# A four-layer graph network on one core: norms by groups, one-hots made before the first tables, layer 2 fed from memory, both directions of layer 3 in one table stage

### What is the reference?

```python
# x: 6250 x 128; src, dst: 106250 edges sorted by dst
h = relu(layernorm(x)); x = x + L0(h)   # two rounds of attention over edges:
    #   xt = h @ W; a = leaky_relu(xt[row] @ att1 + et[col] @ att2)
    #   softmax of a over edges with equal col; eout = segment_sum(.. * xt[row], col)
    #   nout = segment_sum(.. * eout[col], row); h = tanh(layernorm(nout + bias) + h)
h = relu(layernorm(x)); x = x + L1(h)   # msg = relu([h[row], h[col]] @ mW1 + mb1) @ mW2 + mb2
    #   agg = segment_sum(msg, col); relu(relu([h, agg] @ uW1 + ub1) @ uW2 + ub2)
h = relu(layernorm(x)); x = x + L2(h)   # se, de = (h @ W_src + b_src)[src], (h @ W_dst + b_dst)[dst]
    #   t = gelu(gelu(se @ W1a + de @ W1b + b1) @ W2 + b2) @ W3 + b3
    #   gate = sigmoid(gelu(se @ Wg1a + de @ Wg1b + bg1) @ Wg2 + bg2)
    #   segment_sum(gate * layernorm(t), dst) @ W_out + b_out
h = relu(layernorm(x)); x = x + 0.5 * gat(h, W1, src, dst) + 0.5 * gat(h, W2, dst, src)
    #   gat: hW = h @ W, 4 heads; softmax of leaky_relu(e_src[src] + e_dst[dst]) per dst;
    #   segment_sum(hW[src] * att, dst) + b
```

### Which lines change?

The norm's statistics (moments_ve) and its scaling (scale_ve) are parted, and ACT normalises a group of blocks just ahead of that group's transposes, behind the meeting instead of ahead of it. Sweep k moves ahead of the first norm and tables. Sweep b makes its transposes as bf16 products and uses the stored form three times instead of an fp32 copy. Sweep d reads the one-hots of order 0 from memory (384 KB a turn, in two transfers) instead of making and transposing them, its POOL raises eight variances to -0.5 every second turn instead of four every turn, and its last steps lie one turn later. Layer 3 computes the tables of both directions in one stage, stores them group by group in two tables, and goes from the first e to the second with a meeting of four engines (POOL is not in it); the functions blocks_of_pairs_* and pairs_* hold the steps that l3_* held before. The result is finished and stored in four parts.

```diff
+        def meet4(eng):
+            met4[eng.engine] = met4.get(eng.engine, 0) + 1
+            eng.drain().then_inc(s_met4, 1)
+            eng.wait_ge(s_met4, 4 * met4[eng.engine])
...
-        def norm_ve(ve, n, k):
-
-            stats_ve(ve, X, n)
+        def scale_ve(ve, n):
+            ve.wait_ge(s_rstd, n)
             ve.scalar_tensor_tensor(NMN, MVN[:, :, 0], -1.0, RSN, ALU.mult, ALU.mult).then_inc(s_scale, 1)
 
-        def norm_ac(ac, k):
+        def norm_ac(ac, k, i):
+
             ac.wait_ge(s_scale, k)
-            for b in range(NB):
+            b0, n = GROUPS[i]
+            for b in range(b0, b0 + n):
                 last = ac.activation(H[:, b, :], X[:, b, :], ACT.Relu, bias=NMN[:, b:b + 1], scale=RSN[:, b:b + 1])
             last.then_inc(s_normed, 1)
+
+        def normed(eng, k, i):
+            eng.wait_ge(s_normed, NGR * (k - 1) + i + 1)
...
+                    ac.wait_ge(S.sv, at.sv + g - 3)
                     ac.activation(bTBt[r % 4], PS[:, r % 2, :], ACT.Copy).then_inc(s_kt, 1)
-                    turned_ac(ac, at, g, r, bOT, r % 2)
...
-                    pe.wait_ge(S.ot, at.ot + g + 1)
+                    pe.wait_ge(s_kt, CREDIT + NG + g + 1)
                     pe.wait_ge(S.p2, at.p2 + g - 1)
                     for k in range(4):
-                        mm = pe.matmul(PS[:, 2 + r % 2, k:k + 1], bOT[:, r % 2, 128 * k:128 * k + 128],
-                                       B2[:, bass.ds(v[k // 2], 1)], start=True, stop=True)
+                        for i in range(3):
+                            mm = pe.matmul(PS[:, 2 + r % 2, k:k + 1], bTBt[r % 4][:, 128 * k:128 * k + 128],
+                                           BP[:, bass.ds(v[k // 2] * 3 + i, 1)], start=i == 0, stop=i == 2)
                     mm.then_inc(S.sv, 1)
                 if f := turn(j, u, 1):
-                    turn_pe(pe, at, *f, bOH, f[1] % 2, 2)
+                    g, r = f
+                    pe.wait_ge(S.oh, at.oh + g + 1)
+                    pe.wait_ge(s_kt, CREDIT + NG + g - 1)
+                    for k in range(4):
+                        mm = pe.matmul(PS[:, r % 2, 128 * k:128 * k + 128], bOHb[:, r, k, :], identb, start=True, stop=True)
+                    mm.then_inc(S.pt, 1)
...
-                if j >= 6:
+                if j >= 7 and j % 2 == 1:
+
                     g = j - 6
+                    c = slice(g % 4 - 1, g % 4 + 1)
                     po.wait_ge(S.mv, at.mv + g + 1)
-                    po.wait_ge(S.r, at.r + g - 1)
-                    po.tensor_tensor(dRS[:, g % 2, :], dVE[:, g % 2, :], dPW, ALU.pow).then_inc(S.rs, 1)
+                    po.wait_ge(S.gw, at.gw + g - 3)
+                    po.tensor_tensor(dRS[:, c, :], dVE[:, c, :], dPW, ALU.pow).then_inc(S.rs, 2)
                 if j < NG:
                     po.wait_ge(S.z, at.z + j - 3)
                     rows_po(po, p, 0, tab[256], dG, j)
...
+        def d_sp(sp, p):
+            at, ring = raised_before(p)
+            for j in range(NG + 7):
+                if j < NG:
+                    sp.wait_ge(S.ot, at.ot + j - 3)
+                    sp.dma_start(dSTt[:, j % 4, :], oht[0][j, :, 0:256].bitcast(BF16)).then_inc(s_kd[j % 4], 16)
+                if j >= 7:
+                    g = j - 7
+                    sp.wait_ge(S.ag, at.ag + g - 3)
+                    sp.dma_start(dOH[:, g % 4, :, :].rearrange("p k n -> p (k n)"),
+                                 oht[0][g, :, 256:768]).then_inc(s_st[g % 4], 16)
...
-                z, w, l, f = turn(j, u, 6), turn(j, u, 7), turn(j, u, 5), turn(j, u, 0)
-                if x := turn(j, u, 9):
+                z, w, l = turn(j, u, 6), turn(j, u, 8), turn(j, u, 5)
+                if x := turn(j, u, 10):
...
-                if f:
-                    onehot_ve(ve, at, 0, *f, dOH)
+                    ve.wait_ge(S.rs, at.rs + gz - 2 - rz % 2)
+                    ve.tensor_scalar(dVE[:, rz % 4, :], dMV[:, rz % 4, :, 1], EPS, None, ALU.add).then_inc(S.mv, 1)
...
-                    turned_ac(ac, at, *f, dOT, 0)
-                if f := turn(j, u, 7):
+                    g, r = f
+                    streamed(ac, p, g, r)
+                    ac.wait_ge(S.sv, at.sv + g - 1)
+                    ac.activation(dOT[:, r % 2, :], dSTt[:, r % 4, :], ACT.Copy).then_inc(S.ot, 1)
+                if f := turn(j, u, 8):
...
-                if f := turn(j, u, 1):
-                    turn_pe(pe, at, *f, dOH, 0, 1)
-                if f := turn(j, u, 8):
+                if f := turn(j, u, 9):
+                    landed_oh(pe, *f)
                     sum_pe(pe, at, *f, dOH, dR, AGd, 1)
...
         def e_po(po, p, o):
             at, ring = raised_before(p)
-            meet(po)
+            if o == 0:
+                meet(po)
             for g in range(NO):
                 for i in range(2):
                     po.wait_ge(S.r, at.r + 2 * g - 7 + i)
...
                     for k in range(4 * i, 4 * i + 4):
                         t = 8 * g + k
                         po.indirect_dma_start(
-                            out=eG[:, g % 4, k, :], out_offset=None, in_=tab[TW3],
+                            out=eG[:, g % 4, k, :], out_offset=None, in_=tab3[o],
...
+            for i, (b0, n) in enumerate(GROUPS):
+                sp.wait_ge(s_ts3, i + 1)
+                sp.wait_ge(s_ta3, i + 1)
+                for d in range(2):
+                    sp.dma_start(rows_of(tab3[d], b0, n, TW3), TS3[i % 4][:, 0:n, d, :]).then_inc(s_st[i % 4], 16)
...
+        def l3_ac(ac):
+            ac.wait_ge(s_g3t, 1)
+            ac.activation(W3t, PS[:, 7, 0:256], ACT.Copy).then_inc(s_g3c, 1)
+            for t in range(NGR + 2):
+                if f := staged(t, 0):
+                    norm_ac(ac, 4, f[0])
+                if f := staged(t, 1):
+                    i, b0, n = f
+                    ac.wait_ge(s_tr3, i + 1)
+                    if i >= 2:
+                        ac.wait_ge(s_pr3, i - 1)
+                    ac.activation(wk512(i % 2)[:, 0:128 * n], PS[:, i % 2, 0:128 * n], ACT.Copy).then_inc(s_ht3, 1)
+                if f := staged(t, 2):
+                    i, b0, n = f
+                    ac.wait_ge(s_pr3, i + 1)
+                    if i >= 4:
+                        stored3(ac, i - 4)
+                    if i == 0:
+                        ac.wait_ge(s_ac, 2)
+                    for d in range(2):
+                        last = ac.activation(heads(TS3[i % 4][:, 0:n, d, 0:132])[:, :, :, 0:32], rows32(i, d), ACT.Copy)
+                    last.then_inc(s_ta3, 1)
+            pairs_ac(ac, 0)
...
+        def l3_next_ve(ve):
+            ve.tensor_copy(SF3, SF3n).then_inc(s_ts3, 1)
+            blocks_of_pairs_ve(ve, 1)
+            l3_end_ve(ve, 0)
+            ve.wait_ge(s_ts3, NGR + 1)
+            pairs_ve(ve, 1)
...
+        def own_rows_sp(sp):
+
+            for i, (b0, n) in enumerate(PARTS):
+                sp.wait_ge(s_out, i + 1)
+                sp.dma_start(ACC[:, b0:b0 + n, 0:132], rows_of(tab3[1], b0, n, 132)).then_inc(s_hl, 16)
...
-            norm_ve(ve, 1, 1)
+            moments_ve(ve, X)
+            ordered_ve(ve, 0)
+            bits_ve(ve)
+            k_ve(ve)
+            scale_ve(ve, 1)
             for l in range(2):
                 l0_ve(ve, l)
-                if l == 0:
-                    ordered_ve(ve, 0)
-                    bits_ve(ve)
-                    k_ve(ve)
...
-            for d in range(2):
-                l3_ve(ve, d)
-                e_ve(ve, 6 + d, d)
-                meet(ve)
-                l3_end_ve(ve, d)
-                meet(ve)
+            l3_ve(ve)
+            e_ve(ve, 6, 0)
+            meet4(ve)
+            l3_next_ve(ve)
+            e_ve(ve, 7, 1)
+            ve.wait_ge(S.xb, raised_before(8)[0].xb)
+            l3_end_ve(ve, 1)
...
+            k_sp(sp, 0)
+            k_done(sp, 0)
             for l in range(2):
                 l0_sp(sp, l)
-                if l == 0:
-                    k_sp(sp, 0)
-                    k_done(sp, 0)
...
```

More of the change, by code:

```diff
@@ L1270, in body @@
                     ve.wait_ge(S.ag, at.ag + gx + 1)
+                    if o == 1 and gx == 0:
+                        ve.wait_ge(s_hl, 16 * len(PARTS))
                     add(vx, gx, rx, 0)
@@ new lines, in l3_pe @@
+        def l3_pe(pe):
+            pe.wait_ge(s_w3, 320)
+            for d in range(2):
+                tr = pe.transpose(PS[:, 7, 128 * d:128 * d + 128], Wc3[:, 128 * d:128 * d + 128], ident[:, :])
+            tr.then_inc(s_g3t, 1)
+            pe.wait_ge(s_g3c, 1)
+            for d in range(2):
+                mm = pe.matmul(PS[:, 6, 8 * d:8 * d + 8], W3t[:, 128 * d:128 * d + 128], asd[:, 8 * d:8 * d + 8],
+                               start=True, stop=True)
+            mm.then_inc(s_g3p, 1)
+            pe.wait_ge(s_g3r, 1)
+            pe.wait_ge(s_qs, s_qs_at + 1)
+            for h in range(4):
```

(115 more changed lines are left out.)

330 lines of the change are left out of this document (141 added, 189 removed).

### What did one profiled run look like?

One profiled execution on the slowest core, in us unless ns is written; L12 is line 12 of the kernel. 1 busy time (PEld: TensorE's weight loads), 2 busy tenths in 40 slices (PEclk: granted clock), 3 DMA queues, 4 the chain that ended last, 5 costly groups with the idle time before them and its releaser, 6 DMA issues. The chain is left out here.

```text
span 16721.9 us, 183875 instructions
## 1 busy us (share of the span) xinstructions
PE 8740.7 (52%) x47919; PEld 6927.0 (41%) x47919; DVE 8352.2 (50%) x30343; ACT 4801.3 (29%) x13637; POOL 9095.8 (54%) x9336
## 2 busy tenths in 40 slices
PE   2110126566677765666444344459996555545554
PEld 0000013555656655655333233347774333333333
DVE  7444013555544445555333422238996565555556
ACT  0000025333322223333000011126664443434443
POOL 6777751454455545555555456637884444434443
PEclk9999556666655556666555566679997555555555
DMA  0000014111144431111344333323332333333332
GB/s 14 2 6 10 13 69 175 36 37 36 34 103 105 107 83 38 37 37 37 90 103 104 81 96 110 110 85 86 88 88 76 88 91 88 88 83 90 88 90 84
DMA packets 634173, 1206.33 MB, mean 72 GB/s; under 512 B 208682, under 2 KB 319944, under 8 KB 632136
## 3 DMA queue, kind: packets, MB, share of 16 engines
q0 software_dynamic: 305600, 572.24, 15.4%
q1 hardware_dynamic: 327560, 622.33, 11.3%
HBM read 960.69 MB, written 233.16 MB: 71 GB/s over the span
## 5 line engine op out<-in xcount | busy, mean ns | idle before, releaser
L432 POOL DMA_INDIRECT WK<-tab,IDX x4640 | 4420.0, 953 | 4121.0 <-issue 1282.3
L1227 POOL DMA_INDIRECT B<-tab,IDX x1856 | 1761.1, 949 | 2076.7 <-ACT B L1357 1258.3
L1246 DVE TENSOR_REDUCE WK<-PS 128x4 f32<-128x1024 f32 x928 | 1130.9, 1220 | 1228.5 <-remote 1126.1
L755 PE MATMUL PS<-WK 128*128 128x129 f32 x5568 | 1134.6, 366 | 795.3 <-ACT WK L973 707.3
L1372 PE MATMUL PS<-B 27*128 27x512 bf16 x1856 | 777.7, 534 | 1370.1 <-DVE WK L1246 922.8
L718 PE MATMUL PS<-WK,B 128*128 128x2 f32 x3712 | 749.8, 324 | 1353.0 <-DVE WK L631 1347.4
L755 PEld LDWEIGHTS PS<-WK 128*128 128x128 f32 x5568 | 975.6, 264 | 988.6 <-ACT WK L973 748.1
L718 PEld LDWEIGHTS PS<-WK,B 128*128 128x128 f32 x3712 | 755.6, 301 | 1421.9 <-issue 1420.3
L1357 ACT ACTIVATE B<-B 128x33 f32<-128x33 f32 x5568 | 1211.3, 308 | 8.0
L432 POOL DMA_INDIRECT H<-tab,IDX x928 | 901.1, 971 | 348.4 <-issue 256.1
L1405 PE MATMUL PS<-B,H 128*128 128x132 f32 x3712 | 885.5, 431 | 354.5 <-DVE ACC L1259 313.3
(11 more groups left out here) (383 smaller groups left out, 20648.1 us busy)
## 6 DMA issues: line engine op xcount, KB each, us to landing
H<-onehots SPq DMA_DIRECT2D x232, 768.0 KB
onehots<-B SPq DMA_DIRECT2D x232, 384.0 KB
B<-onehots SPq DMA_DIRECT2D x232, 384.0 KB
WK<-onehots SPq DMA_DIRECT2D x232, 384.0 KB
WK<-tab,IDX POOLq DMA_INDIRECT x4640
onehots<-WK SPq DMA_DIRECT2D x232, 256.0 KB
onehots<-B SPq DMA_DIRECT2D x232, 128.0 KB
B<-tab,IDX POOLq DMA_INDIRECT x1856
```

The lines of the kernel that those rows point to most:

```text
L432: po.indirect_dma_start(out=G[:, g % n, k, :], out_offset=None, in_=table, in_offset=bass.IndirectOffsetOnAxis(ap=IDX[:, idx, t:t + 1], ax ...
L755: mm = pe.matmul(AG(r, k // 2), OH[:, r, k, :], R[:, r % 2, k, 0:129], start=k % 2 == 0, stop=k % 2 == 1)
L1227: po.indirect_dma_start(out=eG[:, g % 4, k, :], out_offset=None, in_=tab[TW3], in_offset=bass.IndirectOffsetOnAxis(ap=IDX[:, o, t:t + 1], ...
L1246: ve.tensor_reduce(eM2[:, g, b:b + 2, 2 * i:2 * i + 2, 1] if isinstance(g, int) else eM2[:, bass.ds(g, 1), b:b + 2, 2 * i:2 * i + 2, 1].re ...
```

### What were the times without the change?

| what | value |
|---|---|
| median of 3 runs | 16729.73 us (16678.87 to 16764.01) |
| profiled execution | 16723.66 us, span 16721.9 us |
| busy in the span | POOL 54%, PE 52%, DVE 50%, ACT 29% |
| moved | 1206.33 MB, 72 GB/s |

### What was predicted before the run?

The prediction took the kernel to be bound stage by stage and summed the stages: 25 - 10 - 147 + 30, about 100 us less, giving 16630 us, between 16500 and 16790.

### Did it help?

Slower: a run takes 0.99% more time than it did.

| what | before | after |
|---|---|---|
| median, lowest and highest of 10 runs | 16689.16 us (16677.33 to 16764.01) | 16860.61 us (16830.88 to 16914.5) |
| ratio, 95% interval | | 1.0099 (1.0084 to 1.0114) |
| profiled execution | 16723.66 us | 16953.69 us, span 16951.7 us |
| busy in the span | POOL 54%, PE 52%, DVE 50%, ACT 29% | POOL 54%, PE 49%, DVE 48%, ACT 28% |

The changed kernel is slower by 1%, 171 us. The prediction said 16630 us, in a range that ended at 16790.

A forecast was written before the change was run, and what follows sets the result against it.

The forecast's parts named there:

- Layer 2's sweep: Layer 2's sweep: bound by gathers landing beside 384 KB streamed a turn, about 6.2 us a turn, 30 us more.
- The pairs: Layer 2's sweep: half as many pows, each longer for eight values, save at most 0.2 us a turn, 47 us.
- The clock: Layer 2's sweep, strongest counter-case: stream delays gathers, clock drops, 7 us a turn, kernel 16820 us; slower overall given 0.16.
- The start: Before layer 0's sweeps: one-hot sweep moved first gains 60 us, but normalising and tables then come after it; 25 us more.
- The second kind of sweep of layer 0 (b): Layer 0: GpSimd's issuing sets the pace, TensorE's savings are off the path; 10 us less.
- The joins: Between layers: normalising hidden in the groups and earlier weight loads save 30 us each at layers 1 and 2, 25 at 3.
- Between the two directions of layer 3: Layer 3, between its two sweeps: norm, tables and their store disappear, finishing the first direction stays; 50 us less.
- the output: End of the kernel: finishing and storing the result in parts gives 12 us.

### Why was the prediction wrong?

The measured outcome, 1% slower, comes from one small part of the change: in layer 2's sweep GpSimd raises the variances of two turns to the power together, in every second turn. With a pow in each turn again, and everything else of the change kept, the kernel took 16531.9 us, 0.9903 of the kernel before (0.9877 to 0.9929), against 1.0099 with the pairs. The pairs cost about 330 us. The time shows on TensorE and VectorE and not on GpSimd: in 1200 us of the sweep TensorE's granted clock fell from 1.00 to 0.86, and many of its products were finished later than the record has them. Why the pairs bring this about is open.

- **Layer 2's sweep, forecast 30 us longer.** This is the step that failed, in size and in mechanism. In the profiled execution the sweep went from 1410 to 1880 us; between medians the whole sweep's change cost 313 us (16860.61 less 16547.57 us with the sweep as before). I had taken it to be bound by the landing of gathers beside 384 KB streamed a turn. With the stream and a pow in each turn, it took 1410 us, as before, with DMA at 151 GB/s; with the pairs kept and the one-hots loaded for its first four turns only, it took 1805. Nor did anything wait for a landing: as far as landings are recorded, the last rows of a turn landed 1.8 us after their issue had ended, before and in the changed kernel alike, and in the changed kernel they lay ready at least 6 us before VectorE's sum read them.
- **The pairs, forecast to save up to 47 us.** This sum counted GpSimd's busy time alone: one pow of 1.67 us for two of 1.04. The busy time was saved, and GpSimd then sat idle for 338 of 1200 us ahead of the pows, waiting for the later turn's variance, where 5 were idle before. That rest is a sign and not the loss: in the changed kernel each pow had ended at least 0.85 us before VectorE came to the instruction that needs it, and that instruction was not kept waiting. The step that failed is to take the turn to be GpSimd's work or a landing alone, with nothing said of what the other engines do once GpSimd no longer sets the pace. Two pows of 1.04 us in the pair's place, with nothing saved, gave 17114.43 us against 16668.53 before, and a pow of 1.67 us in each turn only 16742.89. It is the place and not the operation.
- **The clock.** I had named its fall, but put it down to the stream, and at 7 us a turn and 16820 us priced it too low. With the pairs the granted clock of the sweep went from 1.00 to 0.86 with the stream and to 0.88 with nearly none; with a pow in each turn and the stream it stayed at 1.00. At two levels, 1.00 and 0.50, a mean of 0.86 means 0.28 of the time at the lower one, about 336 of 1200 us; work done in that time at half speed is 168 us late at most. But 1200 us held 146 turns, which at 6.05 us are 885 us, so 315 us were lost. The clock as recorded explains at most about half of it; the rest lies in the circle from VectorE's sum to TensorE's products and back, where the products themselves come late (below).
- **The start, forecast 25 us longer**, was 40 us shorter in the changed kernel's profile (gathers of the first sweep from 2785 us, not 2825) and between 80 us shorter and 5 longer in its variants. Which of its terms was off (the tables no longer beside the scatter, or the one-hot sweep moved there) isn't told apart by any run.
- **The second kind of sweep of layer 0 (b), forecast 10 us shorter**, was 50 us longer. TensorE's turning of the one-hots fell from 204.2 to 105.5 of 1200 us, but GpSimd's wait for VectorE grew from 244.6 to 316.8 of 1200 us. No run put this sweep back alone, so the cause stays open.
- **The joins, forecast 147 us shorter**, were right in kind and somewhat short in size: into layer 1 18 us and into layer 2 31 (forecast 30 each), into layer 3 nothing in the changed kernel and 11 in the variant with a pow in each turn (forecast 25). Between the two directions of layer 3 the pause in GpSimd's gathers is 70 us shorter, but GpSimd had by then issued the first 32 gathers of the second direction; the whole of both directions is 56 us shorter in the changed kernel and 41 in that variant (forecast 50). From the last gather to the end of the kernel it was 15 and 10 us less, where 12 were forecast for the output. These are about 120 us in the changed kernel and 115 in that variant, where 147 were forecast.
- **All that isn't layer 2's sweep** gained 149 us between medians, with layer 2's sweep put back as it was, where the start, b and the joins had been forecast to gain 132. That the two are so close is in part luck: the start came out 65 us better than forecast, b 60 us worse.

The sweep before was balanced: GpSimd full at 6.05 us a turn, TensorE busy 1137 of 1200 us. With a pow in each turn, making that pow 0.63 us longer made each turn 0.63 us longer, so GpSimd set the pace or stood at its edge. With the pairs it rested, and the sweep fell into a pattern of two turns in 16.9 us (the median) with a rest on GpSimd and a dip in TensorE's recorded work. The lines of one such pattern in the changed kernel, from TensorE's and VectorE's timeline:

```profile
11590.56 1.89 PE L1220 MATMUL PS<-B,WK 128*128 x8
11592.29 1.05 PE L1196 MATMUL PS<-WT,WK 128*128 128x128 f32 x8
...
11598.94 2.04 PE L1206 MATMUL PS<-X,WT 128*128 128x512 f32 x2 [3.65 <-DVE WK L1100]
```

```profile
11595.29 1.22 DVE L1092 TENSOR_TENSOR H<-PS,H 128x1024 f32<-128x1024 f32 x1 [2.47 <-remote]
11598.10 0.69 DVE L1100 TENSOR_TENSOR WK<-PS,WT 128x512 f32<-128x512 f32 x1 [1.59 <-remote]
```

VectorE's L1092 reads what L1220 wrote. L1220 ends at 11592.45 by the record, and L1092 starts 2.8 us later; L1196 ends at 11593.34, and L1100, which reads it, starts 4.8 us later. Ends of products are modelled in the record, and here the semaphores show them too early: the one that L1220 raises for VectorE is recorded at 11595.22, the one that L1196 raises at 11598.08, each just before VectorE starts. So VectorE was not late, TensorE was. The raise at 11595.22 is 4.66 us behind L1220's start; these eight products take 1.89 us at the full clock and by an estimate from that 3.8 us at half of it. TensorE's next product then waits 3.65 us for L1100. Of 141 recorded raises of this semaphore in 1200 us of the changed kernel, 53 lie over 1 us behind the modelled end; before it is 2 of 102, and with a pow in each turn none of 35.

What the Trainium skill says fits the form of this: "TensorE: Matmul & The Clock Gate", section "HAM oscillation — how this bites in real kernels", tells of a loop in which TensorE's bursts are parted by waits, so that its clock is lowered at each wait and the next burst begins slow. By the recorded work the trace agrees: 4 us in which TensorE has 0.34 us of work (11595 to 11599) are followed by 3 us at a granted clock of 0.50, and 17 us later the same comes again (0.34 of 4 us, then 0.59). By the semaphores it agrees only in part: two products were unfinished in those 4 us, so it is not shown that TensorE was at rest there. The Trainium skill, on that same page, section "Seeing it yourself", warns that single clock events in a trace may be unreliable. The products that are late while the record still says 1.00 bear this out or are another delay, and no run here parts the two.

What stays open: why the place of the pows brings the sweep into this pattern. Four unused transposes a turn on TensorE (ratio 1.018) and one turn more between variance, pow and weight (1.0168) didn't take it out, and no run gave TensorE work in its pauses or held the clock. The eight gathers in a row and GpSimd's wait for two turns' variances were always changed together, and weren't tried apart; since nothing was kept waiting by the gathers or by the pows, neither acts by making another engine wait. With the longer pow in each turn the clock dipped too, now and then, and came back without a lasting pattern (mean 0.99); there GpSimd was full and set the pace, and VectorE's sum started 0.02 us behind the recorded landing of its rows.

The figure of 330 us is a difference of whole kernels, and another sweep moved with it for no reason that I know: the second sweep of kind a in layer 0, with the same code, took 1603 us in the profile of the changed kernel and 1685 with a pow in each turn. By the profiles, layer 2's sweep alone lost 470 us, so 330 is the smaller reading of what the pairs cost.

### What carries over to other kernels?

In a sweep whose engines are all nearly full, don't count a merged operation by its busy time alone: joining two turns' 1.04 us operations saved 0.41 us in two turns and cost about 3 (some 330 us over 116 pairs). Here the in-order queue of GpSimd carried both the gathers and a step of the dependence chain, and keeping that step in each turn was right. Test such a merge by itself, since the rest of this change was worth 165 us with it undone. A gain expected from a full engine holds only while that engine sets the pace. An engine's new idle time need not be the loss: ask first whether anything waited for it, and where TensorE's products seem to end well before their readers start, look at the semaphores.

### What did the hardware show that I had not expected?

- 384 KB streamed in each turn of 6.05 us beside four gathers of 1 KB rows cost the sweep nothing that shows: 1410 us with and without, at 151 and 88 GB/s, with a gather's issue at 970 ns in both.
- A pow on GpSimd takes 1.04 us for 128x4 values and 1.67 us for 128x8.
- Somewhat less work on TensorE left the clock alone: busy 1136.99 or 1034.78 us of 1200, it was granted 1.00 throughout, and with 956.00 us, with the longer pow in each turn, 0.99. With the pairs it had 890.77 us and 0.86, and four more transposes a turn left both where they were (891.54 us, 0.89), as there were fewer turns in the time.
- A product of TensorE can be finished some 5 us after its recorded end: of the recorded raises behind one group of products, 53 of 141 came over 1 us late with the pairs, and 2 of 102 before.
- The second of layer 0's sweeps of kind a, whose code was the same in all kernels, took 1600 to 1740 us in the profiles of the changed ones and 1717 before. I have no cause for it; it isn't in the comparison of layer 2's sweep, but it is in that of whole kernels.
